# Biases as one row spread by a product, a later wait for the LoRA matrix, and a later split of the keys' weight

### What is the reference?

```python
xn = layernorm(x)                                   # (2, 1024, 512)
q = einsum('bse,edh->bsdh', xn, Wq) + bq            # 32 heads of 16
k = einsum('bse,edh->bsdh', xn, Wk) + bk            # 8 heads, repeated 4 times
v = einsum('bse,edh->bsdh', xn, Wv) + bv
attn = softmax(einsum('bsdh,bseh->bsde', q, k) / 4)
x = x + einsum('bsde,bseh->bsdh', attn, v)
scores = xn @ gate_w.T + gate_b                     # picks one rank of 8, 16, 32, 64
x = x + xn @ W.T + b + (xn @ A[:r].T @ B[:, :r].T)  # weight 1: one rank is taken
# layer 1: causal attention with 32 heads and rotary embedding, then a mix of 4 LoRA experts
```

### What was edited?

1. The biases come as one row into partition 0; GpSimd writes a row of ones; TensorE multiplies the two into PSUM (512 and 260 columns) ahead of tile 0; ScalarE copies 260 columns to SBUF, VectorE reduces the others straight from PSUM.
2. The wait for lb0 stands at the product that reads it.
3. ScalarE copies wk inside step 0: the first copy ahead of the rank columns of tile 1, the second behind them. VectorE takes the four low parts together, as the last work of step 0.

```diff
@@ sync
             sp.dma_start(xs[:, 0, :], x_t[0]).then_inc(x_in[0], 16)
+            sp.dma_start(bias_row, biases_d.unsqueeze(0)).then_inc(S["bias_in"], 16)
             for c in range(CH):
...
-            sp.dma_start(biases[:, NQ:], biases_d.partition_broadcast(P)).then_inc(S["bias_in"], 16)
@@ gpsimd
+            g.memset(one_row, 1.0).then_inc(S["one_row_r"], 1)
@@ tensor, step
-                    pe.wait_ge(S["lb0_in"], 16)
...
                 pe.wait_ge(S["midt_r"], t + 1)
+                if t == 0:
+                    pe.wait_ge(S["lb0_in"], 16)
                 te.matmul(b_p2, mid_t[:, :], lb0[:, :], start=False, stop=True).then_inc(S["p2_full"], 1)
@@ tensor, ahead of tile 0
+            pe.wait_ge(S["one_row_r"], 1)
+            pe.wait_ge(S["bias_in"], 16)
+            te.matmul(b_own, one_row, bias_row[:, n_bias:], start=True, stop=True)
+            te.matmul(b_p2[:, 0:n_bias], one_row, bias_row[:, 0:n_bias], start=True, stop=True).then_inc(S["bias_full"], 1)
@@ scalar, step
                     exponentials0(t)
+                    if t == 0:
+                        act.wait_ge(wff_low, CH)
+                        act.wait_ge(S["wk_in"], 16)
+                        sc.copy(flat(high_ps), flat(raws[0][:, :, :]))
                     rank_columns(t + 1)
+                    if t == 0:
+                        sc.copy(flat(wk_p[0][:, :, :]), flat(raws[0][:, :, :])).then_inc(S["wk_r"], 1)
@@ scalar, ahead of step 0
             normal(0, 1)
+            act.wait_ge(S["bias_full"], 1)
+            sc.copy(biases[:, NQ:3 * NQ + NG0], b_p2[:, 0:n_bias]).then_inc(S["bias_r"], 1)
...
             normal(1, 1)
-            act.wait_ge(wff_low, CH)
-            high_of(raws[0], wk_p, "wk_r", "wk_in", 16, high_ps)
@@ vector, step
                     scores0(t, 0)
                     stats(t + 2, 1)
-                    low_of(t, 0)
                     scores0(t, 1)
                     maxima0(t)
                     less_maxima0(t)
                     first_sum(t)
-                    low_of(t, 1)
                     routing(t + 1)
                     stats(3, 1)
-                    low_of(t, 2)
-                    low_of(t, 3)
+                    for c in range(CH):
+                        low_of(t, c)
@@ vector, ahead of step 0
-            dve.wait_ge(S["bias_in"], 16)
-            v.tensor_reduce(bias0[:, 0:NQ], raw_bq.rearrange("p (f r) -> p f r", r=REP), AX.X, ALU.add).then_inc(S["wq_sum"], 1)
+            dve.wait_ge(S["bias_full"], 1)
+            v.tensor_reduce(bias0[:, 0:NQ], b_own.rearrange("p (f r) -> p f r", r=REP), AX.X, ALU.add).then_inc(S["wq_sum"], 1)
+            dve.wait_ge(S["bias_r"], 1)
```

More of the change, by code:

```diff
@@ L245, in build @@
             pass
+        n_bias = 2 * NQ + NG0
+        with nc.sbuf_tensor("bias_rows", [P, n_bias + EMB + P], F32) as bias_rows:
+            bias_row, one_row = bias_rows[0:1, 0:n_bias + EMB], bias_rows[0:1, n_bias + EMB:]
         wq_p = [sb("wq_hi", [P, CH, EMB], F32R), sb("wq_lo", [P, CH, EMB], F32R)]
@@ L289, in build @@
         gt1, eq1 = (b_own[:, 416 + n * 16:432 + n * 16].rearrange("p (m n) -> p m n", m=NEXP) for n in range(2))
-        names = """memz consts bias_in lb0_in wk_in wv_in wq_in wo_in tab_in stair_in
+        names = """memz consts bias_in one_row_r bias_full bias_r lb0_in wk_in wv_in wq_in wo_in tab_in stair_in
             wq_sum w0_r wff_r wk_r wv_r wq_r wq_ps wq_done wo_r wo_low stair_r
```

### What does the profiler show before the change?

The page is one execution under the profiler, slowest core; times in us unless marked ns, Lnnn a source line. Parts: engine busy times, 40 slices in busy tenths (PEclk is TensorE's granted clock), DMA queues, the critical chain, the costliest instruction groups (busy, mean ns, idle before and its releaser), DMA issues.

```text
span 270.9 us, 4762 instructions; the slowest of 8 cores (265.4 to 270.9 us)
## 1 busy us (share of the span) xinstructions
PE 230.7 (85%) x1629; PEld 154.7 (57%) x1629; DVE 200.5 (74%) x492; ACT 128.5 (47%) x239; POOL 120.5 (44%) x119
## 2 busy tenths in 40 slices
PE   0656986999989999999886996449999899999974
PEld 0344764777767878788564751015656566666542
DVE  2666499899999998879899289674788988883101
ACT  3477256843646454531524541005587655766320
POOL 4027374795577889988313800012317512313000
PEclk9987699999999999999999899555999999999997
DMA  7996047400102202022266035624997530000002
GB/s 167 284 299 199 0 134 181 148 8 1 40 20 59 58 2 58 0 66 69 57 122 155 2 87 124 135 66 87 199 224 142 105 50 4 0 3 3 0 2 77
DMA packets 32613, 23.30 MB, mean 86 GB/s; under 512 B 23501, under 2 KB 27085, under 8 KB 32206
## 3 DMA queue, kind: packets, MB, share of 16 engines
q1 hardware_dynamic: 32078, 22.97, 35.5%
q0 software_dynamic: 512, 0.03, 0.1%
HBM read 18.50 MB, written 4.46 MB: 85 GB/s over the span
## 4 chain that ended last, share of the span: by engine, by line
PE 57%; DVE 19%; DMA 10%; issue 5%; ACT 3%; POOL 3%; SPq 2%; DVEq 0%; POOLq 0%; ACTq 0%
PE ps L564 20%; PE ps L774 8%; PE ps L754 7%; PE ps L726 7%; PE ps L570 4%; DMA raws<-in_wk 4%; DVE ps L1150 3%; DMA raw<-in_w0r 2%; PE ps L576 2%; PE ps L671 2%; DVE ps L1168 2%; PE ps L814 2%; DMA k_stk<-kparts 2%; DVE stat L1109 1%; PE ps L760 1%
## 5 line engine op out<-in xcount | busy, mean ns | idle before, releaser
L1072 ACT ACTIVATE probs<-ps 128x1024 f32<-128x1024 f32 (+3 forms) x64 | 43.6, 710 | 49.7 <-PE ps L754 36.3
L1385 DVE CUSTOM_DVE_ANT_0 masked<-ps,stair 128x512 bf16<-128x512 f32 x64 | 41.5, 687 | 12.3 <-PE ps L726 11.9
L726 PE MATMUL ps<-k_stk,q_stk 96*128 96x512 bf16 x96 | 37.5, 423 | 5.8 <-DMA k_stk<-kparts 2.9
L488 POOL TENSOR_TENSOR prod_av<-pe,qkv 128x1024 f32<-128x1024 f32 x15 | 35.7, 2395 | 10.3 <-ACT pe L963 10.3
L477 POOL TENSOR_TENSOR prod_qk<-qkv 128x1024 f32<-128x1024 f32 x16 | 37.9, 2380 | 4.3 <-DVE ps L1168 3.2
L754 PE MATMUL ps<-q_stk,k_stk 98*128 98x256 bf16 (+5 forms) x256 | 31.9, 241 | 2.3 <-DMA q_stk<-shift_t 2.3
L754 PEld LDWEIGHTS ps<-q_stk,k_stk 98*128 98x128 bf16 x256 | 20.6, 100 | 12.9 <-DMA q_stk<-shift_t 3.2
L542 POOL TENSOR_SCALAR_AFFINE_SELECT probs<-probs 128x512 f32<-128x512 f32 x16 | 10.2, 638 | 39.6 <-ACT probs L1072 39.6
L448 POOL TENSOR_TENSOR rstd<-vare,neg_half 128x1 f32<-128x1 f32 x16 | 8.8, 550 | 40.1 <-DVE vare L1114 37.6
L529 POOL DMA_DIRECT2D q_stk<-shift_t x16 | 8.5, 535 | 38.0 <-DVE shift_t L1403 38.0
L774 PE MATMUL ps<-probs,vpad 128*32 128x256 f32 (+5 forms) x512 | 24.4, 311 | 0.0
(11 more groups left out here) (170 smaller groups left out, 526.3 us busy)
## 6 DMA issues: line engine op xcount, KB each, us to landing
kparts<-part SPq DMA_DIRECT2D x16, 192.0 KB, 3.4
xs<-in_x SPq DMA_DIRECT2D x8, 256.0 KB, 5.3
k_stk<-kparts SPq DMA_DIRECT2D x8, 192.0 KB, 3.4
k_stk<-kparts SPq DMA_DIRECT2D x12, 128.0 KB, 4.1
k_stk<-kparts SPq DMA_DIRECT2D x4, 384.0 KB, 5.9
raws<-in_wq SPq DMA_DIRECT2D x4, 256.0 KB, 4.8
raws<-in_wff SPq DMA_DIRECT2D x4, 256.0 KB, 9.3
raws<-in_wk SPq DMA_DIRECT2D x1, 1024.0 KB, 9.5
```

What stands on the lines that cost most here:

```text
L488: g.tensor_tensor(prod_av[:, d:d + h], pe0[:, d:d + h].unsqueeze(2).broadcast_to([P, h, HKV, HD]), val.unsqueeze(1).broadcast_to([P, h, HK ...
L726: te.matmul(bank, q_stk[u % NSTK][0:KR, h, qt * P:(qt + 1) * P], k_stk[u % NSTK][0:KR, h, kh * HALF:(kh + 1) * HALF], start=True, stop=Tru ...
L1072: sc.activation(probs[:, n % P_RING, :, q0:QS], src, ACT.Exp, scale=SM_SCALE).then_inc(S["x_read"], 1)
L1385: v.tensor_tensor_reduce(masked[:, k % 2, :], src, stair[:, :], 1.0, -3.0e38, ALU.add, ALU.max, col).then_inc(S["s_read"], 1)
```

### How long did it take before?

| what | value |
|---|---|
| time, median of 3 runs | 274.75 us (272.55 to 277.82) |
| the profiled execution's own time | 272.85 us |
| its span, slowest core (all: 265.4 to 270.9) | 270.9 us |
| TensorE busy | 230.7 us, 85% |
| VectorE busy | 200.5 us, 74% |
| ScalarE busy | 128.5 us, 47% |
| GpSimd busy | 120.5 us, 44% |
| chain that ended last | TensorE 57%, VectorE 19%, DMA 10% |
| transfer of wk, 1024 KB | 9.5 us from issue to landing |
| transfer of the biases, 386 KB | 7.9 us |

### Faster or slower?

New time over old: 0.9943, so faster.

The changed kernel took 271.92 us (median of 20 runs, 270.33 to 273.33) against 274.11 us of the kernel before in the same comparison (20 runs). The ratio is 0.9943, with a 95% interval of 0.992 to 0.9966: 0.57% faster, or about 1.6 us (0.0057 x 274.11), between 0.9 and 2.2 us by the interval. The ratio leaves out the slow executions of both kernels, which is why its 1.6 us is less than the 2.2 us between the two medians. The forecast was 273.0 us, and 1.7 us of gain.

A forecast was written before the change was run, and what follows sets the result against it. After the first 45 us the chain of waits runs through VectorE, then TensorE, so early gains should reach the end. 0.4 us plus about 1.3 us gives 1.7 us: 273.0 us predicted, range 270.3 to 275.9.

The forecast's parts named there:

- The copies of the keys' weight delay TensorE: Before tile 1: ScalarE's two copies, 1.87 and 1.89 us, delayed the LoRA transposition's copy; TensorE waited 2.33 us for it.
- The wait for the LoRA matrix gives little by itself: Tile 0's feed-forward products: the wait stopped TensorE 2.88 us, but split weights set their pace, so moving it alone gives little.
- The feed-forward weights land earlier and are split 0.6 us sooner: Weight load: without 386 KB of spread biases the feed-forward weights land up to 1 us earlier, counted as 0.6 us.
- TensorE starts tile 1 about 2.9 us earlier: Start of tile 1: earlier feed-forward weights and moved key copies together let TensorE start about 2.9 us earlier.
- The clock may be worth up to 1.9 us: Tile 1 on TensorE, granted clock 0.55: fewer gaps may bring full clock earlier, up to 1.9 us; about 1.3 counted.
- VectorE gives much back, as the late second copy holds its four low parts: VectorE in tile 1: second copy until 33.9, low parts end near 36.4 as before; only 0.40 us is gained.
- The sum of 1.7 us: Whole kernel: total gain, 0.4 us before the residual sum plus about 1.3 us.
- Slower by a VectorE that falls behind with POOL waiting: Tiles 1 and 2: late low parts make POOL's products wait, about 2 us back, to 277 us; slower by over 2%: 0.03.

### Why was the prediction right in its total and wrong in some terms?

The main cause of the measured 0.57% is TensorE's clock in the first projection of tile 1, lost in a pause just ahead of it and kept when the pause is gone. In the kernel before, TensorE paused between the feed-forward products of tile 0 and the transposition of tile 1 (2.33 us on the slowest core), since ScalarE copied the keys' weight first. The granted clock was 1.00 when the pause began. On six of eight cores it came out of the pause at a granted clock of 0.50 to 0.58 (window 26 to 29 us), which is the 1.2 GHz level; products of 452 columns came 0.38 us apart instead of 0.21 us, and from ScalarE's copy of the LoRA transposition to VectorE taking tile 1's rows 6.2 to 7.7 us passed instead of 4.7 us. This interval is the stretch named below, quick where it took less than 5.3 us. Three measurements show it. Their intervals, 0.4 to 0.7% either way, leave room for some tenths of a percent from other terms:

- With six idle products put into the pause of the kernel before, and nothing of the change, all eight cores had the quick stretch and the kernel took 0.9935 of before (0.988 to 0.999), the same as the whole change (0.9943, 0.992 to 0.9966).
- With a pause put back into the changed kernel it took 1.0185 of before (1.012 to 1.0251), and no core had the quick stretch.
- The keys' weight moved alone gave 0.9945 (0.9907 to 0.9983), and the bias row with the later wait for the LoRA matrix alone 0.9957 (0.9921 to 0.9993). Either one removes or shortens the pause, so either gives the gain, and the two don't add.

A sum of the medians says the same. ScalarE's copy of the LoRA transposition came only 0.83 us earlier in the changed kernel, and the new place of the keys' copies costs VectorE 2.3 us between tile 1's rows and its residual sum (7.88 instead of 5.55 us, nearly alike on every core). Without the 2.0 us of the clock the residual sum would, by this estimate, have come about 1.5 us later than before, and it came 0.6 us earlier.

The Trainium skill's page "TensorE: Matmul & The Clock Gate", section "HAM oscillation — how this bites in real kernels", describes TensorE falling to half its clock in a wait for data and beginning the next piece of work slow. The trace agrees on six of the eight cores of the kernel before, at 0.50 to 0.58 after the pause, against 1.00 in the changed kernel without it (core 1, 25.6 to 32.9 us); the wait here is for ScalarE and not for a transfer.

Point by point:

- **The copies of the keys' weight delay TensorE: right.** The prediction named them as the larger piece, with TensorE's wait of 2.33 us behind them. In the changed kernel this wait is gone.
- **The wait for the LoRA matrix gives little by itself: right.** Moved alone it gave 1.0007 (0.9966 to 1.0047): the products that it let start early then waited 2.47 us (core 7) for VectorE's split of the second of the four parts of their weight.
- **The feed-forward weights land earlier and are split 0.6 us sooner: wrong.** The last low part came at 21.93 instead of 20.85 us (medians over cores), 1.1 us later. ScalarE no longer waited for the feed-forward weight, but for the first weight, whose low parts ended at 14.52 instead of 13.30 us. The row of biases was put ahead of it in the queue, which moved its first issue from 1.26 to 1.72 us. In the three other kernels with the row the low parts ended 0.6 to 0.7 us later than before (13.87, 14.00 and 14.04 us), in the three that kept the old transfer between 0.0 and 0.4 us later (13.33, 13.41 and 13.68 us). Why it is more than the 0.46 us of issue stays open.
- **TensorE starts tile 1 about 2.9 us earlier: wrong in size.** The LoRA copy ahead of it came 0.83 us earlier in the median (24.57 against 25.40 us), for the reason just given. With the keys' weight moved alone and the old transfer it came 2.2 us earlier (23.19 us). The rows of tile 1 were nonetheless taken 2.9 us earlier (29.41 against 32.33 us), because the clock made up the rest.
- **The clock may be worth up to 1.9 us: right, and it was the heart of it.** The stretch at issue shrank from 6.72 to 4.72 us in the median, 2.0 us. The prediction held it for uncertain and gave it 1.3 us. In the changed kernel all eight cores had the quick stretch, in the kernel before two. Against the kernel with only the LoRA wait moved, whose time is that of before, the median shrank by 1.8 us (6.55 to 4.72); on cores 0 to 3 alone, the shorter ones of the profile before, by 0.8 us (5.47 to 4.71).
- **VectorE gives much back, as the late second copy holds its four low parts: right.** They ended at 35.69 us where they had ended at 35.77 us, though tile 1's rows came 2.9 us earlier. From those rows to the residual sum VectorE took 7.88 instead of 5.55 us and gave back 2.3 us, where the prediction had it give back 2.5 us (2.9 less 0.4). The prediction then added the 1.3 us of the clock behind this, and so had the residual sum 1.7 us earlier; the clock was already in the 2.9 us, and the sum moved by 0.58 us (37.88 to 37.30).
- **The sum of 1.7 us: right in size (1.6 us measured), in part by luck.** The earlier start was taken 2.1 us too large (1.7 us of it the split), and the clock gave the same 2 us back, so the rows of tile 1 came as early as forecast because two errors of about 2 us cancelled. In the single profiles the first stage ended only 0.5 us earlier (139.61 against 140.12 us); beside the kernel with only the LoRA wait moved, which has the time of before, it is 1.0 us, and on cores 0 to 3 alone the stage ended about 1 us later than before (139.87 against 138.82 us). Over all 64 core timelines of the eight kernels a later stage end came with a later core end at 1.1 us per us, which suggests that delays of the first stage reach the end. The single profiles thus don't show where the 1.6 us are won; the cause rests on the times of the runs with the pause filled and put back.
- **Slower by a VectorE that falls behind with POOL waiting: did not happen.** VectorE waited 1.53 us before the low parts and was still no later than before.

### What carries over to other kernels?

A pause of TensorE can cost its own length and then the clock: look behind each wait at the granted clock and at the spacing of equal products, on every core and not on one. Ask which pieces of a change remove the same pause, since their gains don't add, and whether a new order makes another pause further on. Where an engine must wait anyway, idle products in the pause can be worth as much as taking the pause away (0.9935 against 0.9943 here).

### What did the runs show that was not expected?

- The clock behind the same pause differed between cores of one execution: two of eight cores of the kernel before kept 1.00, one behind a short pause (1.3 us), one behind a pause of 3.0 us. With the LoRA wait moved alone, none kept the quick stretch.
- The granted clock in the windows doesn't always tell the pace. In the kernel with the biases and the LoRA wait alone, core 2 showed 1.00 throughout 15 to 33 us, and its products of 452 columns came 0.38 us apart until 29.1 us and 0.21 us apart after. Cores 1, 5 and 7 of the changed kernel also showed 1.00 while their products of 512 columns, ahead of tile 1, came 0.43 us apart, against 0.23 us apart later. The Trainium skill, "TensorE: Matmul & The Clock Gate", section "Seeing it yourself", warns that the clock's events in a trace can be unreliable; these cores agree.
- A pause put into the changed kernel cost more than the first stage shows: the stage ended 4.05 us later than in the changed kernel (143.66 against 139.61 us), but the time rose by 2.4% (1.0185 / 0.9943), about 6.6 us. Where the other 2.6 us went wasn't tried.
- With both key copies ahead of the rank columns the first stage ended 1.7 us earlier in the profile (0.7 us of it from an earlier split of the feed-forward weight), and the time did not fall measurably (0.9948 against 0.9943). TensorE then paused 2.5 to 2.8 us for the rank columns of tile 1, and on four of eight cores the granted clock fell to 0.50 behind that.
- A loss of clock is left in the changed kernel. TensorE waits 2.1 to 2.5 us for the second part of the feed-forward weight of tile 0, and on cores 0, 3, 4 and 6 products of 512 columns came 0.22 to 0.27 us apart ahead of this wait and 0.42 to 0.44 us apart behind it; on the other four they came 0.42 to 0.43 us apart ahead of it already. Filling that wait wasn't tried.
